# Patch embedding in eight 128-feature pieces over all tokens, eight PSUM banks open side by side

## What was changed

The patches of all 1024 tokens get one buffer, and all eight PSUM banks are used, one for each group. SP asks for the bias first, then eight times for one piece of 128 features: its weights (96 KB, runs of 768 bytes) and its patches for all tokens (512 KB, runs of 4 KB); each piece has a semaphore of its own that counts both transfers. Behind the eight pieces SP asks for the two text transfers, which were ACT's, and waits for them. TensorE puts the bias in all eight banks, and then for each piece runs eight matmuls, one for each bank. The loops are written out. A bank is finished only in the last piece; DVE copies banks 0, 2, 4 and 6 to `h` and ACT banks 1, 3, 5 and 7. GpSimd makes `ones` before `ident`. Nothing outside `embed` is edited.

```diff
-        pat = [k.sb(f"pat{u}", [128, FC, 128], ctx=ctx) for u in range(LANES)]
+        pat = k.sb("pat", [128, FC, B * PT], ctx=ctx)
-        acc = [k.ps(f"tok_ps{u}", [128, 512], ctx) for u in range(LANES)]
+        acc = [k.ps(f"tok_ps{u}", [128, 512], ctx) for u in range(GROUPS_OF)]
...
+        def put_away(engine, copy, groups):
+            for u in groups:
+                engine.wait_ge(embedded, u + 1)
+                for b in range(2):
+                    copy(h[0:PT, 4 * u + 2 * b:4 * u + 2 * b + 1, :], acc[u][b * PT:b * PT + PT, None, 0:D])
 
         @block.sync
         def _(sp):
-            sp.dma_start(w[:], tok_wT.rearrange("(c p) n -> p c n", p=128)).then_inc(w_in, 16)
-            sp.dma_start(bias[:], tok_b).then_inc(w_in, 16)
-            with sp.Fori(0, turns) as i:
-                for u in range(LANES):
-
-                    sp.wait_ge(embedded, i * LANES + u + 1)
-                    sp.dma_start(pat[u][:], src[:, :, ds((i * LANES + u) * 128, 128)]).then_inc(pat_in[u], 16)
+            sp.dma_start(bias[:], tok_b).then_inc(bias_in, 16)
+            for c in range(FC):
+                sp.dma_start(w[:, c, :], tok_wT[c * 128:c * 128 + 128]).then_inc(feature_in[c], 16)
+                sp.dma_start(pat[:, c, :], patchesT[c * 128:c * 128 + 128]).then_inc(feature_in[c], 16)
+            tx = txt.rearrange("b t d -> t b d")
+            hv = h[:, :, :].rearrange("p (b a) d -> p b a d", a=2)
+            sp.dma_start(hv[PT:H2, :, 0, :], tx[0:H2 - PT]).then_inc(txt_in, 16)
+            sp.dma_start(hv[:, :, 1, :], tx[H2 - PT:128]).then_inc(txt_in, 16)
+            sp.wait_ge(txt_in, 32)
...
+        @block.tensor
+        def _(pe):
+            pe.wait_ge(bias_in, 16)
+            pe.wait_ge(consts, 3)
+            for u in range(GROUPS_OF):
+                pe.matmul(acc[u][:, 0:D], ones[:], bias[:], start=True, stop=False)
+            for c in range(FC):
+                pe.wait_ge(feature_in[c], 32)
+                for u in range(GROUPS_OF):
+                    last = pe.matmul(acc[u][:, 0:D], pat[:, c, u * 128:u * 128 + 128], w[:, c, :], start=False, stop=(c == FC - 1))
+                    if c == FC - 1:
+                        last.then_inc(embedded, 1)
+
+        @block.vector
+        def _(dve):
+            put_away(dve, lambda out, x: nc.vector.tensor_copy(out, x), range(0, GROUPS_OF, 2))
 
         @block.scalar
         def _(act):
...
+            put_away(act, lambda out, x: nc.scalar.activation(out, x, ACT.Copy), range(1, GROUPS_OF, 2))
```

More of the change, by code:

```diff
@@ L80, in embed @@
     PF, PT = 1024, 64
-    FC = PF // 128
+    FC, GROUPS_OF = PF // 128, B // 2
     with ExitStack() as ctx:
-        pat = [k.sb(f"pat{u}", [128, FC, 128], ctx=ctx) for u in range(LANES)]
+        pat = k.sb("pat", [128, FC, B * PT], ctx=ctx)
         w = k.sb("tok_w", [128, FC, D], ctx=ctx)
@@ L86, in embed @@
         ones = k.sb("tok_ones", [1, 128], ctx=ctx)
-        acc = [k.ps(f"tok_ps{u}", [128, 512], ctx) for u in range(LANES)]
[L88 to L91, removed]
-        block = ctx.enter_context(nc.Block())
+        acc = [k.ps(f"tok_ps{u}", [128, 512], ctx) for u in range(GROUPS_OF)]
@@ new lines, in embed @@
+        bias_in, txt_in, consts, embedded = k.sem("bias_in"), k.sem("txt_in"), k.sem("tok_consts"), k.sem("embedded")
+        feature_in = [k.sem(f"feature_in{c}") for c in range(FC)]
+        block = ctx.enter_context(nc.Block())
+        def put_away(engine, copy, groups):
[3 more added lines that the diff above has]
+                    copy(h[0:PT, 4 * u + 2 * b:4 * u + 2 * b + 1, :], acc[u][b * PT:b * PT + PT, None, 0:D])
@@ new lines, in _ @@
+            sp.wait_ge(txt_in, 32)
+        @block.gpsimd
+        def _(pool):
+            nc.gpsimd.memset(ones[:], 1.0).then_inc(consts, 1)
+            nc.gpsimd.memset(k.ident[:], 0.0).then_inc(consts, 1)
+            pool.wait_ge(consts, 2)
+            nc.gpsimd.affine_select(out=k.ident[:], in_=k.ident[:], compare_op=ALU.not_equal, fill=1.0,
+                                    base=0, pattern=[[-1, 128]], channel_multiplier=1).then_inc(consts, 1)
+        @block.tensor
[10 more added lines that the diff above has]
+                        last.then_inc(embedded, 1)
```

## The program it belongs to

```python
def _L0_tok_ref(x, w, b):                 # x (16, 1, 256, 256), w (192, 1024), b (192)
    patches = _patchify(x)                # (16, 64, 1024)
    return jnp.einsum('bld,td->blt', patches, w) + b
...
    h = _L0_tok_ref(x, L0_tok_w, L0_tok_b)
    h = jnp.concatenate([h, txt], axis=1)           # (16, 192, 192)
    h = h + _L0_attn_ref(_layernorm(h, axis=-1), L0_attn_Wq, L0_attn_Wk, L0_attn_Wv)
    ...
```

## The kernel as it stood

| What | Value |
|---|---|
| time, median of 3 runs (lowest to highest) | 2672.78 us (2672.32 to 2676.34) |
| profiled execution: its own time, its span | 2677.54 us, 2675.4 us |
| share of the span: PE, PEld, DVE, ACT, POOL | 88%, 76%, 50%, 32%, 18% |
| mean granted TensorE clock | 0.907 |
| start of the step after `embed` (SP's first transfer of it) | 48.64 us |

### Profiler output for the unedited kernel

How to read it: one execution, slowest core, us unless ns; L and a number is a source line. 1 busy time by engine, 2 the same in 40 slices (tenths; PEclk the granted TensorE clock), 3 DMA queues, 4 the chain that set the end, 5 groups by cost and what they waited for, 6 DMA issues and landing times. The chain is left out here.

```text
span 2675.4 us, 52026 instructions
## 1 busy us (share of the span) xinstructions
PE 2346.2 (88%) x17821; PEld 2039.7 (76%) x17821; DVE 1339.4 (50%) x3887; ACT 852.6 (32%) x2082; POOL 493.8 (18%) x583
## 2 busy tenths in 40 slices
PE   6968999995998489997999766999978899999997
PEld 5967999993666389986788655778747788888886
DVE  1665333333786711112688743555566446372744
ACT  0421222222555033332232212343444343343421
POOL 0214322221332334443122101000011000010100
PEclk8978999995787699998999856999989999999999
DMA  4103545512110267673000001000000452726355
GB/s 105 26 23 113 180 139 169 178 46 54 33 34 16 81 198 243 213 228 104 18 18 9 1 1 28 8 7 9 7 12 26 142 146 66 205 54 174 90 150 156
DMA packets 241583, 234.74 MB, mean 88 GB/s; under 512 B 29624, under 2 KB 223022, under 8 KB 241326
## 3 DMA queue, kind: packets, MB, share of 16 engines
q1 hardware_dynamic: 226798, 203.52, 26.8%
q0 software_dynamic: 11520, 27.54, 3.1%
q10 hardware_dynamic: 3136, 2.03, 0.3%
HBM read 277.77 MB, written 35.45 MB: 117 GB/s over the span
## 5 line engine op out<-in xcount | busy, mean ns | idle before, releaser
L740 PE MATMUL f_pg<-f_vxT,f_w 128*128 128x128 f32 x2112 | 261.2, 278 | 3.0 <-DVE f_vxT L810 3.0
L740 PEld LDWEIGHTS f_pg<-f_vxT,f_w 128*128 128x128 f32 x2112 | 251.8, 194 | 7.9 <-DVE f_vxT L810 4.4
L752 PE MATMUL f_po<-f_wd,f_hid 128*128 128x192 f32 x1440 | 254.3, 326 | 1.2 <-DVE f_vout L836 0.7
L752 PEld LDWEIGHTS f_po<-f_wd,f_hid 128*128 128x128 f32 x1440 | 231.2, 190 | 2.0 <-issue 1.7
L713 POOL DMA_INDIRECT f_answers<-f_vout,f_to_row x120 | 118.5, 987 | 418.6 <-DVE f_vout L834 250.7
L821 DVE TENSOR_TENSOR f_hid<-f_silu,f_pg 128x128 f32<-128x128 f32 x336 | 81.5, 283 | 218.8 <-ACT f_silu L789 204.0
L789 ACT ACTIVATE f_silu<-f_pg 128x128 f32<-128x128 f32 x336 | 78.2, 276 | 292.9 <-PE f_pg L746 275.2
L794 ACT ACTIVATE f_hid<-f_pg,f_b 128x128 f32<-128x128 f32 x384 | 111.2, 368 | 186.8 <-issue 102.2
L810 DVE COPY f_vxT<-f_pt 128x256 f32<-128x256 f32 x120 | 50.5, 421 | 208.5 <-PE f_pt L732 208.5
L746 PE MATMUL f_pg<-f_vxT,f_wr 64*128 64x128 f32 x2112 | 150.9, 284 | 0.0
L1900 DVE TENSOR_REDUCE a_low<-a_s_bank 96x6 f32<-96x1152 f32 x64 | 86.7, 1354 | 116.5 <-PE a_s_bank L1755 116.1
(11 more groups left out here) (396 smaller groups left out, 4807.2 us busy)
## 6 DMA issues: line engine op xcount, KB each, us to landing
f_wd<-in_L_ffn_W SPq DMA_DIRECT2D x64, 576.0 KB
f_wd<-in_L_ffn_WdT SPq DMA_DIRECT2D x56, 576.0 KB
f_w<-in_L_ffn_W SPq DMA_DIRECT2D x64, 384.0 KB
f_w<-in_L_ffn_WgT SPq DMA_DIRECT2D x56, 384.0 KB
f_w<-in_L_ffn_WuT SPq DMA_DIRECT2D x56, 384.0 KB
s_w<-in_w SPq DMA_DIRECT2D x64, 288.0 KB, 3.7
f_wr<-in_L_ffn_W SPq DMA_DIRECT2D x128, 96.0 KB
s_w<-in_w SPq DMA_DIRECT2D x64, 192.0 KB, 4.1
```

The source lines that it names most:

```text
L740: pe.matmul(pg[j][:, a * ROWS:(a + 1) * ROWS], lift[a][r][:, j * 128:j * 128 + 128], xT[r][:, 0, :], start=(a == 0), stop=False, skip_grou ...
L752: last = pe.matmul(po[:, 0:D], hid[r][:, j, :], wd[r][:, j, :], start=(at == 0), stop=(at == FC - 1))
```

## Forecast, written ahead of the run

Transfers, then TensorE, laid end to end were taken to bound `embed`; bias matmuls to 8.7 us, piece 0 to 14.1, TensorE to 33.1, copies to 34.5, barrier to 34.8. 2672.78 - 13.8 = 2659.0 us, range 2654.0 to 2664.5.

## Measured

New time over old: 0.9927, so faster.

| | before | after |
|---|---|---|
| median of 8 runs | 2674.61 us | 2652.66 us |
| ratio of the runs, with its 95% interval | | 0.9927 (0.9904 to 0.9949) |
| TensorE's first matmul | 14.42 us | 2.06 us |
| its last one of the step ends | 47.47 us | 31.28 us |
| the next step's first transfer | 48.64 us | 32.31 us |

One of the eight runs before took 5809.58 us and is left out of the ratio. The change makes the kernel faster by 0.7%, 14 to 26 us by the interval. In the profiled executions the step itself is 48.64 - 32.31 = 16.33 us shorter; 13.8 had been forecast.

A forecast was written before the change was run, and what follows sets the result against it.

The forecast's parts named there:

- The start: Head of `embed`: bias lands at 3.0 us (2.6 to 3.4), bias matmuls take 5.4 plus 0.24, ending at 8.7.
- Pieces and text hidden: Transfers in `embed`: at 256 GB/s, 2.4 us a piece, all pieces early; text lands near 29.7 us, under TensorE.
- The clock's rise: TensorE in `embed`: upper level only after the first real matmuls; piece 0 takes 5.4 us, to 14.1.
- early rise: Rival, TensorE in `embed`: bias matmuls raise the clock; step ends at 32.4 us, gain 16.2, total 2656.6; chance 0.20.
- late rise: Rival, TensorE in `embed`: clock rises 10 us from 8.7 on; step ends at 37.3 us, gain 11.3, total 2661.4; chance 0.13.
- The fast matmuls: TensorE after piece 0: 112 instructions at 0.167 us plus 0.33 take 19.0 us, ending at 33.1.
- The copies: End of `embed`: DVE copies four banks to 33.9 us; ACT's eight copies of 0.40 us run from 31.3 to 34.5.
- lower level throughout: Rival, TensorE in `embed`: waits for each piece, clock never rises; step ends at 55.2 us, 6.6 slower, 2679.4; chance 0.04.
- transfers never bound it: Rival judged, `embed`: pieces and text at 131 GB/s take 50 us; step ends near 53, about 2677, no gain; chance 0.04.
- Code written out: Rival, `embed`: loading written-out code costs at most 4.0 us, total 2663; chance 0.09 together with middling transfers.

The follow-up runs named there:

- second pair: Kernels before and after, each run again unchanged with a profile: the step ended at 48.59 us before and 31.85 after, ratio 0.9914.
- bank-by-bank run: The kernel after, but TensorE runs all eight pieces of one bank before the next bank, with the same transfers: step ends at 41.49 us.

## Review

### Why the prediction was right, point by point

The mechanism held: transfers went under TensorE, and the step's end was set by TensorE's instructions and the copies behind them. The size was under-forecast: the step ended at 32.31 us and not 34.8, and the kernel's gain was about 19.5 us (0.9927 of 2674.61) and not 13.8. The median of 2652.66 us lies 1.3 us below the lower end of the stated range, 2654.0.

*The start.* Right in mechanism: the bias landed at 2.06 and not 3.0 us, so this term was 0.94 too dear; the row of 96 KB in 2.2 us was too far from 768 bytes, and even the lower bound of 2.6 was too high. The bias matmuls ended 5.4 us later as reckoned, without the 0.24 for the start that I added.

*Pieces and text hidden.* Right: no wait from the first piece on. I reckoned with 256 GB/s; the later pieces flowed at 406 and the text at 209, and both errors were under TensorE. The warning of the Trainium skill (DMA: Bandwidth & Descriptors, section Bandwidth) against cutting transfers up, whose figures are for transfers issued from GpSimd, was not borne out: 16 transfers of 96 and 512 KB, queued from SP one behind the other, reached the 406.

*The clock's rise.* The value taken, after the first real matmuls, was the one seen: at about 13 us, against 14.1 forecast. The early rise did not come, and the run with 128-row bias shows that it was the rows of the bias matmuls that made the difference; the late rise did not come either.

*The fast matmuls.* 112 in 18.0 us and a short rest, against 19.0 forecast: 0.161 us each. My 0.167 spread the longer first spacing of the run in the earlier trace rows over its 23.

*The copies.* ACT's copy took 0.325 us, not 0.40, and the tail was 1.03 us and not 1.7.

TensorE thus ended 1.8 us earlier than the forecast 33.1 and the tail was 0.7 shorter, together the 2.5 us at the step's end. That the result stands so near the number of the rival with the early rise (step's end at 32.4 us, gain 16.2) is chance: its mechanism did not happen, TensorE ended at 31.28 and not at its 30.7, and the shorter tail made up for it.

The rest of the gap lies behind the step. Part of it is the step that follows: from its start to the router's last matmul it took 133.9 and 132.2 us in the two profiles of before, and 131.4 and 130.6 in the two of after, and the clock rose sooner in the latter. I had allowed a microsecond or two either way there. Later steps vary more than that from one execution to the next. From the last `a_xT` copy of the third layer's attention to the ACT table load in the tree of experts behind it, the first pair of profiles has 66.1 us before and 62.1 after, but the second pair 65.0 and 68.9. Whether the change shifts the odds of the clock there stays open; the two pairs of profiles don't settle it, and the interval of 14 to 26 us also holds the step's 16.3 us with no gain behind it.

*The rivals.* The kernel never ran at the lower level throughout, and transfers never bound it. Code written out cost nothing that can be seen: the 112 instructions stand 0.161 us apart. The bank-by-bank run shows what waiting for each piece would have cost: 9.2 us.

### What to carry to other kernels

Where a step begins with a long wait for transfers and goes on with a long run of matmuls, cut the transfers along the summed dimension and give each piece to all open sums at once, so that each piece brings more matmul time than its transfer takes; one sum after the other can't get past its first sum before the last piece is there. (What the cut gives over whole groups asked for without waits was only estimated.) Ask for what the matmuls need first, and move the rest behind all of it; moved only behind the first part, it comes back as a wait later. Look at whether the first matmuls and the pauses at step boundaries leave TensorE at its lower level: here 128-row instead of one-row first matmuls gave 2.0 to 2.9 us, and matmuls without a purpose in a pause of just under 5 us gave another 5.5 in the next step.

### What the runs showed of the hardware that was not expected

One-row float32 matmuls took as long as 128-row ones at the lower level (16 in about 5.4 us), but the upper level came 4.8 and 5.7 us after the first matmul in the two profiles where they used 128 rows, and 10 to 11 us after it in the four where they used one.

The granted clock column reads 1.00 from the start of an execution although the first matmuls run at half the speed (32 instructions in 5 us from 7 us on with the 128-row bias, 15 in 4.7 before); only the spacing of instructions shows it.

The text alone, 768-byte runs, flowed at 209 GB/s with the DMA engines fully busy, about half of the 406 GB/s of the pieces, most of whose bytes come in runs of 4 KB. The length of the runs is not the whole reason: in the kernel before, with weights and text in flight, both in 768-byte runs, it had been 312. Why the text is slower stays open.
